# Mixer: skip term and carried state summed in PSUM, C stored by batch, and a quarter's norms on all partitions

### What does this kernel compute?

```python
bc = jnp.einsum('bti,oi->bto', value, W_bc).reshape(Bsz, Tlen, H, 4, N)
bc = bc / (jnp.sqrt(jnp.sum(bc * bc, axis=-1, keepdims=True)) + EPS)
Bz, Bx, Cz, Cx = (bc[..., 0, :], bc[..., 1, :], bc[..., 2, :], bc[..., 3, :])
def step(carry, inp):
    ...
    z = S[..., None] * (z - dtE * A[None, :, :, None] * s + dtE * (Bz_t[..., None] * u_t[:, :, None, :]))
    s = s + dtE * z + dtE * (Bx_t[..., None] * u_t[:, :, None, :])
    y = jnp.einsum('bhn,bhnd->bhd', Cz_t, z) + jnp.einsum('bhn,bhnd->bhd', Cx_t, s)
    return ((z, s), y)
_, ys = jax.lax.scan(step, init, (tm(u), tm(dt), tm(kd), tm(Bz), tm(Bx), tm(Cz), tm(Cx)))
y = (y + skip * value) * jax.nn.silu(gate)
return jnp.einsum('bti,oi->bto', y, W_out)
```

### What does the change do?

- `mixed_states` has two more matmuls for a quarter: a diagonal matrix of the skip weights times the values, and the identity times the old state. Both add to the PSUM tile that holds the output and the new state. `post` then has no operation for the skip term and none for adding the old state, and makes both rows of the state product in one operation of 512 elements in place of two of 256.
- `read_out` writes C ordered by batch, so that `causal_products` and `mixed_states` stream 64 columns that lie side by side, where they lay 4 elements apart. Its operation has as many elements as before.
- The sums of squares of a quarter, 32 rows of 256 columns, lie as four pieces of 64 columns on 128 partitions, where they were four row blocks of 32 for all heads, with 256 columns, of which a quarter used some. Each of the 8 matmuls of 256 columns of a quarter becomes four of 64. The four ScalarE operations and the VectorE product with the other factors have 64 columns in place of 256, and the store to DRAM has 32 KB in place of 128 KB.
- The other factors (`pq`) are loaded by 24 small transfers for a unit in place of 3, later in the unit, into one buffer instead of two.

```diff
--- before.py
+++ after.py
@@ -46,8 +46,7 @@
     c = {}
     c["ident"] = np.eye(P, dtype=np.float32)
     jn = np.arange(P) // N
-    hn = jn[:, None] * G + np.arange(G)[None]
-    c["sel"] = (hn[:, :, None] == np.arange(H)[None, None]).astype(np.float32)
+    c["sel"] = (jn[:, None] * 2 + SLIDE == np.arange(H + SLIDE)[None]).astype(np.float32)
     c["causal"] = (np.arange(L)[None] >= (np.arange(P) % L)[:, None]).astype(np.float32)
     r = np.ones((P, UT), np.float32)
     r[:, ::L] = 0
@@ -400,6 +399,8 @@
 
 GP = G // 2
 UQ = NU // B
+SLIDE = 25
+TC = UT // 4
 
 
 def mixer(nc, d, st, wbc, x, x1):
@@ -415,13 +416,13 @@
             return ctx.enter_context(nc.semaphore(name))
 
         ident = sb("ident", [P, P])
-        sel = sb("sel", [P, G, H])
+        sel = sb("sel", [P, H + SLIDE])
         causal = sb("causal", [P, L])
         resetm = sb("resetm", [P, UT])
         wout = sb("wout", [P, 4, DM])
         amat = sb("amat", [P, G])
         nega = sb("nega", [P, G])
-        skip = sb("skip", [P, 4])
+        skip = sb("skip", [P, GP, P])
         one = sb("one", [P, 1])
         epsb = sb("epsb", [P, 1])
         tiny = sb("tiny", [P, 1])
@@ -431,7 +432,6 @@
         coef = sb("coef", [P, 2, G, UT])
         uu = sb("uu", [P, 2, 2, LANES])
         pinv = sb("pinv", [P, G, UT])
-        iqe = sb("iqe", [P, LANES])
         pend = sb("pend", [P, 2, LANES])
         em = sb("em", [P, 2, 2, LANES])
         valt = sb("valt", [P, 2, 4, UT])
@@ -440,12 +440,11 @@
         xs = sb("xs", [P, 2, DM])
         bc = sb("bc", [P, GP, 4, 2, UT])
         sq = sb("sq", [P, 2, 2, UT])
-        nr = sb("nr", [P, UT])
-        pq = sb("pq", [P, 2, UT])
+        nr = sb("nr", [P, TC])
+        pq = sb("pq", [P, GP, TC])
         fb = sb("fb", [P, 2, 2, UT])
         fc = sb("fc", [P, 2, 2, UT])
-        m1 = sb("m1", [P, 2, UT])
-        m2 = sb("m2", [P, 2, UT])
+        mo = sb("mo", [P, 2, 2, UT])
         km = sb("km", [P, J, UT])
         btt = sb("btt", [P, 2, B, P])
         hc = sb("hc", [P, GP, 2, 2, B, DH])
@@ -538,9 +537,13 @@
 
             def load_small(u):
                 for q in range(3):
-                    sp.dma_start(pq[H * q:H * q + H, u % 2, :], par(u, q)).then_inc(pq_in, 16)
+                    for j in range(J):
+                        for i in range(2):
+                            r = 2 * J * q + 2 * j + i
+                            sp.dma_start(pq[r::H], par(u, q).rearrange("(j g i) (c t) -> j i c g t", j=J, i=2, c=4)[j, i]) \
+                                .then_inc(pq_in, 16)
                 for j in range(J):
-                    sp.dma_start(iqe[N * j:N * j + N, :].rearrange("p (g b) -> p g b", b=B),
+                    sp.dma_start(pend[N * j:N * j + N, 0, :].rearrange("p (g b) -> p g b", b=B),
                                  heads(par(u, 2)[:, UT - B:UT], j)).then_inc(iqe_in, 16)
 
             def load_valt(u):
@@ -563,11 +566,10 @@
 
             def store_factors(n):
                 sp.wait_ge(fac_ready, n + 1)
-                sp.dma_start(st["fac"][n], nr[:]).then_inc(fac_out, 16)
+                sp.dma_start(st["fac"][n].rearrange("r (c t) -> c r t", c=4), nr[:]).then_inc(fac_out, 16)
 
             def load_factors(dst, signal, n, c0):
-                gp = n % GP
-                src = st["fac"][n].rearrange("(c j g i) t -> g j c (i t)", c=4, j=J, g=GP)[gp]
+                src = st["fac"][n].rearrange("(c j i) t -> j c (i t)", c=4, j=J)
                 for j in range(J):
                     sp.dma_start(dst[N * j:N * j + N].rearrange("p c i t -> p c (i t)"),
                                  src[j, c0:c0 + 2].unsqueeze(0).broadcast_to([N, 2, 2 * UT])).then_inc(signal, 16)
@@ -635,13 +637,14 @@
                     load_sg(u)
                 load_output_factors(n0 + 2)
                 if more:
-                    load_small(u + 1)
                     load_coefs(u + 1, 1)
                 if u > 0:
                     store_x(u - 1)
                 store_factors(n0 + 3)
                 load_input_factors(n0 + 3)
                 load_output_factors(n0 + 3)
+                if more:
+                    load_small(u + 1)
                 if u > 0:
                     sp.wait_ge(x_out, 16 * B * u)
                     load_x(u)
@@ -678,15 +681,17 @@
             def summed(u, gp, half):
 
                 n = GP * u + gp
-                g = 2 * gp + half
                 pe.wait_ge(sq_ready, 4 * n + 2 * half + 2)
                 if half == 0 and n > 0:
                     pe.wait_ge(nr_square, n)
                 for i in range(2):
                     for v in range(2):
                         c = 2 * i + v
-                        mm = pe.matmul(ssp[H * c:H * c + H, 0:UT], sel[:, g, :], sq[:, i, v, :],
-                                       start=(half == 0), stop=(half == 1))
+                        s = SLIDE - (2 * J * c + half)
+                        for q in range(4):
+                            mm = pe.matmul(ssp[H * q:H * q + H, 0:TC], sel[:, s:s + H], sq[:, i, v, q * TC:(q + 1) * TC],
+                                           start=(half == 0 and c == 0), stop=(half == 1 and c == 3),
+                                           skip_group_check=True)
                 mm.then_inc(sums_done, 1)
 
             def inputs_turned(u, gp):
@@ -711,7 +716,7 @@
                                 r = slice(N * j, N * j + N)
                                 mm = pe.matmul(kp[L * i:L * i + L, j, b * L:(b + 1) * L],
                                                turns(bc[r, gp, v, i, :])[:, :, b],
-                                               turns(bc[r, gp, 2 + v, i, :])[:, :, b],
+                                               bc[r, gp, 2 + v, i, b * L:(b + 1) * L],
                                                start=(v == 0), stop=(v == 1), skip_group_check=True)
                 mm.then_inc(k_full, 1)
 
@@ -730,10 +735,14 @@
                             for j in range(J):
                                 r = slice(N * j, N * j + N)
                                 pe.matmul(yp[r, b * L:(b + 1) * L], hpad[r, v, i, b, :],
-                                          turns(bc[r, gp, 2 + v, i, :])[:, :, b],
+                                          bc[r, gp, 2 + v, i, b * L:(b + 1) * L],
                                           start=(b == 0 and i == 0 and v == 0), stop=False, skip_group_check=True)
                     if b == 0 and more:
                         summed(un, gn, 1)
+                pe.matmul(yp[:, 0:UT].rearrange("p (b t) -> p t b", b=B), skip[:, gp, :], turns(valt[:, u % 2, gp, :]),
+                          start=False, stop=False, skip_group_check=True)
+                pe.matmul(yp[:, UT:2 * UT], ident[:], hc[:, gp].rearrange("p v i b e -> p (v i b e)"),
+                          start=False, stop=False, skip_group_check=True)
                 for v in range(2):
                     for b in range(B):
                         for j in range(J):
@@ -833,7 +842,7 @@
                 act.wait_ge(sums_done, 2 * n + 2)
                 if n > 0:
                     act.wait_ge(fac_out, 16 * n)
-                nc.scalar.activation(nr[:], ssp[:, 0:UT], ACT.Ln, bias=tiny[:, 0:1]).then_inc(nr_square, 1)
+                nc.scalar.activation(nr[:], ssp[:, 0:TC], ACT.Ln, bias=tiny[:, 0:1]).then_inc(nr_square, 1)
                 act.wait_ge(nr_square, n + 1)
                 nc.scalar.activation(nr[:], nr[:], ACT.Exp, scale=0.5).then_inc(nr_root, 1)
                 act.wait_ge(nr_root, n + 1)
@@ -924,8 +933,7 @@
 
                 return v.unsqueeze(len(v.shape)).broadcast_to([*v.shape, DH])
 
-            for i in range(2):
-                V.memset(pq[:, i, :], 1.0)
+            V.memset(pq[:], 1.0)
             V.memset(hc[:], 0.0)
             V.memset(hpad[:], 0.0)
             V.memset(tiny[:], SMALLEST)
@@ -1011,14 +1019,14 @@
                 dve.wait_ge(nr_ready, n + 1)
                 u = n // GP
                 if n % GP == 0:
-                    dve.wait_ge(pq_in, 48 * (u + 1))
-                V.tensor_tensor(nr[:], nr[:], pq[:, u % 2, :], ALU.mult).then_inc(fac_ready, 1)
+                    dve.wait_ge(pq_in, 16 * 24 * (u + 1))
+                V.tensor_tensor(nr[:], nr[:], pq[:, n % GP, :], ALU.mult).then_inc(fac_ready, 1)
 
             def ends(u):
                 dve.wait_ge(pinv_ready, u + 1)
                 dve.wait_ge(iqe_in, 64 * (u + 1))
                 link(V.tensor_copy(pend[:, 1, :].rearrange("p (g b) -> p g b", b=B), pinv[:, :, UT - B:UT]))
-                link(V.tensor_tensor(pend[:, 0], pend[:, 1], iqe[:], ALU.mult))
+                link(V.tensor_tensor(pend[:, 0], pend[:, 1], pend[:, 0], ALU.mult))
                 link(V.tensor_tensor(em[:], phi[:, L], pend[:].unsqueeze(2).broadcast_to([P, 2, 2, LANES]), ALU.mult))
 
             def inputs(u, gp):
@@ -1034,12 +1042,12 @@
                 for i in range(2):
                     need(scaled[i])
```

(42 more changed lines are left out.)

### What does the profiler show before the change?

The page is one execution under the profiler, slowest core; times in us unless marked ns, Lnnn a source line. Parts: engine busy times, 40 slices in busy tenths (PEclk is TensorE's granted clock), DMA queues, the critical chain, the costliest instruction groups (busy, mean ns, idle before and its releaser), DMA issues. The chain is left out here.

```text
span 3042.2 us, 82540 instructions
## 1 busy us (share of the span) xinstructions
PE 2793.8 (92%) x33952; PEld 2126.0 (70%) x33952; DVE 2064.4 (68%) x7111; ACT 1054.0 (35%) x2107; POOL 286.7 (9%) x227
## 2 busy tenths in 40 slices
PE   7955999999999999999999999589879999999998
PEld 3434777787787778778777788433335667888887
DVE  8658999999999999999999899555556101111111
ACT  4633433333343333334333333133324221333332
POOL 0000000000000000000000000000000651443334
PEclk9977999999999999999999999789988999999999
DMA  8874354244435424432542442200006333777776
GB/s 280 233 205 112 74 129 108 71 117 116 102 70 139 107 70 110 123 95 70 140 109 65 112 117 81 83 19 1 1 4 252 114 116 94 200 200 197 194 200 182
DMA packets 250252, 366.08 MB, mean 120 GB/s; under 512 B 58795, under 2 KB 173116, under 8 KB 239164
## 3 DMA queue, kind: packets, MB, share of 16 engines
q1 hardware_dynamic: 227452, 335.99, 39.7%
q0 software_dynamic: 22464, 25.31, 3.9%
HBM read 264.99 MB, written 99.84 MB: 120 GB/s over the span
## 5 line engine op out<-in xcount | busy, mean ns | idle before, releaser
L674 PE MATMUL ring<-valt,wbc 128*128 128x256 f32 x4096 | 956.4, 390 | 32.5 <-DMA valt<-valt_scratch 28.8
L674 PEld LDWEIGHTS ring<-valt,wbc 128*128 128x128 f32 x4096 | 784.2, 195 | 171.4 <-issue 60.9
L826 ACT COPY bc<-ring 128x512 f32<-128x512 f32 x256 | 149.9, 585 | 719.0 <-PE ring L674 719.0
L989 DVE TENSOR_TENSOR uu<-phi,coef 128x64 f32<-128x64 f32 x2048 | 364.9, 221 | 2.3 <-issue 0.2
L995 DVE TENSOR_TENSOR phi<-phi,uu 128x64 f32<-128x64 f32 x2048 | 364.8, 221 | 0.0
L2149 DVE TENSOR_SCALAR f_yr<-fp_y,f_meta 128x256 f32<-128x256 f32 x124 | 54.3, 480 | 421.7 <-PE fp_y L1959 421.7
L732 PE MATMUL yp<-bc,hpad 32*32 32x64 f32 x8192 | 260.4, 289 | 4.0 <-DVE hc L1097 4.0
L732 PEld LDWEIGHTS yp<-bc,hpad 32*32 32x32 f32 x8192 | 225.5, 121 | 50.0 <-issue 49.9
L1959 PE MATMUL fp_y<-f_w,f_hT 128*128 128x256 f32 x992 | 230.7, 386 | 7.9
L2033 ACT ACTIVATE f_hT<-fp_h,f_b 128x256 f32<-128x256 f32 x248 | 117.4, 473 | 328.3 <-PE fp_h L1950 328.3
L1950 PE MATMUL fp_h<-f_xrt,f_w 128*128 128x256 f32 x992 | 226.8, 382 | 0.9 <-ACT f_xrt L2022 0.9
(11 more groups left out here) (233 smaller groups left out, 3767.6 us busy)
## 6 DMA issues: line engine op xcount, KB each, us to landing
f_w<-in_W_dram SPq DMA_DIRECT2D x128, 512.0 KB, 4.5
coef<-par_scratch SPq DMA_DIRECT2D x128, 256.0 KB
fb<-fac_scratch SPq DMA_DIRECT2D x256, 128.0 KB, 3.4
fc<-fac_scratch SPq DMA_DIRECT2D x256, 128.0 KB, 3.9
xg_scratch<-f_fill SPq DMA_DIRECT2D x16, 1032.0 KB, 17.5
f_xr<-xg_scratch SPq DMA_DIRECT2D x64, 258.0 KB, 4.8
vtok_scratch<-p_vtok SPq DMA_DIRECT2D x32, 512.0 KB, 7.9
dub<-vtok_scratch SPq DMA_DIRECT2D x16, 1024.0 KB, 7.3
```

The lines of the kernel that those rows point to most:

```text
L674: mm = pe.matmul(ring[:, p % 2, v * UT:(v + 1) * UT], wbc[:, k, g, first + v, :], valt[:, u % 2, k, :], start=(k == 0), stop=(k == 3))
L826: nc.scalar.copy(bc[:, gp, first:first + 2, i // 2, :], o).then_inc(bc_ready, 1)
L989: made[k] = mark(V.tensor_tensor(uu[:, k].rearrange("p i (g b) -> p i g b", b=B), phi[:, t, ::-1, k, :].rearrange("p i (g b) -> p i g b", ...
```

### What were the times without the change?

| | us |
|---|---|
| median of 3 runs (3049.0 to 3051.97) | 3051.43 |
| profiled execution, its own time | 3044.03 |
| its span | 3042.2 |
| TensorE busy | 2793.8 (92%) |
| VectorE busy | 2064.4 (68%) |
| ScalarE busy | 1054.0 (35%) |

### What was predicted before the run?

Neither engine alone was taken to set the end; TensorE had the least room. Its 0.3 us more work and 0.6 us less waiting a quarter gave 0.3 us over 64 quarters, about 20 us: 3030 us, range 2985 to 3072.

### Did it help?

The kernel now needs 1.6% less time.

The changed kernel takes 2998.95 us, the kernel before, measured beside it, 3050.22 us: ratio 0.9844, 95% interval 0.9828 to 0.9859, or 51 us faster. The profiled execution's span is 2997.1 us, 45.1 us less than before. Nearly all of it is in the mixer: VectorE's last product of norms and factors starts at 1907.4 us before and at 1865.5 us after, and its last output sum at 1954.8 and 1911.5 us, 43.3 us earlier.

The account below looks back on a forecast made before the run.

Parts of the forecast that it names:

- the balance on TensorE: Mixer, TensorE: 0.3 us more work a quarter, some 0.6 us less waiting; 0.3 us over 64 quarters, about 20 us.
- The size of the spacing: State products on TensorE, reading C side by side: at most 1.24 us a quarter comes back; half taken, 0.6 us.
- The two new matmuls: Mixer, TensorE: four instructions of 256 columns at 0.233 us, so 0.93 us more a quarter.
- A term that was missing: Mixer, VectorE: loses about 1.1 us a quarter by skip operation, state sum and factor product; C's write got no price.
- The waits: ScalarE's shorter norm chain brings factors somewhat earlier, taking waits from VectorE and so from TensorE; no separate size for VectorE.
- The way to the other side: TensorE: adjoining columns give nothing, skip product at half rate; 1.4 us more against 1.15 idle, about 3075 us; slower 0.32.

### Why the direction was right and the size wrong

The prediction was 3030 us, 20 us faster; measured were 2998.95 us, 51 us faster than the 3050.22 us of the kernel before. The direction came out right in part by luck, since the time was worked out on an engine that didn't set it.

**The cause, as measured.** Before the change VectorE, with the way of its own factors through DRAM, set the pace of the mixer. With TensorE's work cut by 103.5 us and VectorE's left alone (C streamed side by side, its write untouched), the kernel took 3052.06 us against 3047.76, a ratio of 1.0016 (0.9996 to 1.0036). The change is faster because VectorE ends up with 28.7 us less to do (2035.7 against 2064.4 us) and waits 22.7 us less for factors from DRAM (44.5 against 67.2 us). The change has three main parts: C by batch (C stored so that the 64 columns which TensorE streams lie side by side), the spread norms (a quarter's sums of squares laid on 128 partitions with 64 columns in place of 256) and the sums in PSUM (two matmuls add the skip term and the old state). They were tried in these sets (the norms alone and the sums in PSUM alone were not):

- C by batch alone costs 40 us (3090.61 against 3051.07 us): its scattered write adds 42 us to VectorE, and the room it makes on TensorE is worth nothing there.
- With the spread norms added to that, the kernel takes 3035.67 us; VectorE's wait for factors falls from 65.4 to 25.8 us. The product on VectorE takes 222 ns in place of 424, and the store has 32 KB in place of 128 KB. ScalarE's shorter norms (1174 ns a quarter in place of 1815) have no part in the wait: VectorE's product was hardly ever kept waiting (1.6 us in all before). The wait is for what follows the product, the store and the loads. The other factors are also loaded later in the unit, behind this store in place of ahead of it; what the smaller store and what the moved loads gave was not tried apart.
- With the sums in PSUM as well, VectorE has 55 us less to do. This needs the room on TensorE: without C by batch the sums and the norms together bring only 14 us (3037.12 against 3051.07 us), with TensorE busy for 2836.4 us and VectorE waiting 81.7 us for input factors and 38 us for TensorE's products.

**The step that failed: the balance on TensorE.** The prediction said that neither engine alone sets the end, and then balanced TensorE, as the one with the least room: 0.3 us more work a quarter against 0.6 us less waiting, so 0.3 us over 64 quarters. Both terms came out the other way: TensorE has (2793.8 - 2731.3) / 64 = 0.98 us less work a quarter, and between 300 and 1850 us it is idle for 86 us, where it was for 70. And it was the balance of an engine that wasn't the limit, as the run with TensorE's work cut alone shows. What the time followed was VectorE: 28.7 / 64 = 0.45 us less work a quarter and 22.7 / 64 = 0.35 us less waiting for factors. A busy share of 96% against 95% did not show which engine was the limit. The waits, each followed one step back, pointed to it: between 300 and 1850 us TensorE waited 30.3 us for VectorE's B, while VectorE waited 0.2 us for TensorE's products, and 64.6 us for factors, which come from a product of its own that was hardly ever kept waiting (1.6 us).

**The size of the spacing.** The prediction took half of at most 1.24 us a quarter for the state products. They gave (260.4 - 144.8) / 64 = 1.81 us: they went from 31.8 to 17.4 ns each, below the 22 ns that the bound was made of, which is what another product with 64 adjoining columns (the masked causal products with the values) took before. The doubt whether spacing was the cause is settled: with the state products alone reading 4 apart again, their group went from 144.8 to 262.6 us. The causal products, whose spacing is the same, gave 0.12 us a quarter (152.3 to 144.7 us); why they hardly feel it was not tried. The Trainium skill, SBUF — State Buffer, "Door 1: The DMA port swizzle" says that accesses within one 16-byte line run at full bandwidth and that each step to another line costs. Four f32 are 16 bytes, so each of these columns lies in another line, and by that rule the trace of the state products agrees (31.8 against 17.4 ns), that of the causal products barely (18.6 against 17.6 ns). The same note of the Trainium skill counts 4 f32 as a stride that is free; the state products differ, and the measurement decides.

**The two new matmuls.** The prediction priced them at 0.93 us a quarter, by the mean of the projections. They took (44.9 + 39.2) / 64 = 1.31 us.

**A term that was missing.** The prediction let VectorE lose about 1.1 us a quarter and gave the write of C by batch no price. The 1.1 us held: with the changed kernel's C written plainly, VectorE has (2064.4 - 1994.9) / 64 = 1.09 us less to do than before. The scattered write adds (2035.7 - 1994.9) / 64 = 0.64 us, so 0.45 us was left. At the end this mattered little: with the plain write the changed kernel took 2990.87 us, 8 us less, as VectorE's waits for factors and for TensorE grew.

**The waits.** That factors would come earlier and take waits from VectorE was said, and is what happened, but it was put down to ScalarE's shorter chain, which VectorE had not been waiting for, and no number was put on it. It was 22.7 us in the whole change, and 40 us where the norms were added to C by batch.

**The way to the other side.** The prediction's strongest reason for a slower kernel was that the skip product, which scatters its output in PSUM, might run at half rate. It took 44.9 us in all against 39.2 us for its sister with the identity, 15% more. The Trainium skill, PSUM — Partial Sum Buffer, "Specifications (TRN2)" says that any access pattern that isn't contiguous slows matmuls significantly. By that rule the trace agrees in sign, at 15%.

**What was given back.** TensorE, sooner at the second half of the sums of squares, now waits there for ScalarE. The timeline of TensorE in the changed kernel (start, us, work, and in brackets idle time and its releaser):

```profile
1242.05 0.65 PE L737 MATMUL yp<-bc,hpad 32*32 32x64 f32 x32
1243.29 0.65 PE L692 MATMUL ssp<-sq,sel 128*32 128x64 f32 x32 [0.59 <-ACT sq L838]
1243.88 1.54 PE L737 MATMUL yp<-bc,hpad 32*32 32x64 f32 x96
...
1246.99 0.51 PE L761 MATMUL yp<-km,dub 128*32 128x64 f32 x21
1249.09 0.33 PE L761 MATMUL yp<-km,dub 128*32 128x64 f32 x9 [1.59 <-issue]
```

This wait of 0.59 us comes in nearly every quarter; idle time ahead of the sums went from 18.8 to 48.9 us. The last two lines show another kind: 1.59 us in the middle of a run of products that has only one wait, at its start. The view names nothing that it waited for ("issue"). Idle time of this kind in the products of B and of the masked causal products with the values went from 2.2 and 10.0 us to 21.7 and 16.6 us. The DMA records point to a cause. Instructions come by DMA queues of their own; for the larger one, q8, the page of the changed kernel has 274 packets of 4.49 MB in all, so 16 KB each. Between 300 and 1900 us TensorE has 24 such gaps of 0.5 us or more, 43.6 us in all, and 22 of them end 1.2 to 1.6 us after one of these transfers of 16 KB has ended (the gap above 1.35 us after), though such moments make up under a tenth of the stretch. Before the change all 8 such gaps do (15.3 us), and with the reads of C alone side by side 39 of 42 (75.0 us). So TensorE most likely stood there without instructions; this is read from the times alone, and no run changed the loading. The run with TensorE's work cut alone shows that this was not what the end hung on before the change, though its gaps were longer; how much the gaps cost after it was not tried.

### What carries over to other kernels?

Where two engines are both at 95%, busy shares don't tell which one is the limit. Follow each engine's waits back to where they start: a wait that comes back to the engine's own earlier work, here VectorE's product through DRAM, is not the other engine's doing. A run that changes one engine's work and leaves the other's decides it. A change that moves work from one full engine to another needs its two halves together: here the relief of VectorE was worth 14 us without room on TensorE, and room on TensorE was worth nothing without the relief. When a layout is turned for a reader's sake, price the writer's scattered access as well.

### What was not expected of the hardware?

- A stream of 64 f32 columns 4 elements apart cost the state products (32 by 32 tiles) 31.8 ns each against 17.4 ns side by side, but the causal products (32 by 64 tiles) 18.6 against 17.6 ns.
- A VectorE operation on 512 f32 took 1060 ns when each written element lay 64 elements from the one before it, against 686 ns in order; VectorE's read of PSUM with the same spacing (the product with the gate) took 417 ns for 256 elements, no more than the 425 ns that its form from SBUF took before.
- TensorE's gaps of 0.5 us or more without a wait ended 1.2 to 1.6 us after a 16 KB transfer of instructions in 22 of 24 cases in the changed kernel, 43.6 us of gaps in all.
